# Scores and similarities in four 32-row groups, two pairs at once in a loop of two halves

### What is the reference?

```python
scores = einsum('bhqk,bhsk->bhqs', q, k) * scale        # 16 heads of width 8, S = 64
attn = softmax(where(causal, scores, -inf), axis=-1)
x = layernorm(x + einsum('hdv,bhsv->bsd', o_w, einsum('bhqs,bhsk->bhqk', attn, v)))
sim = einsum('bhnd,bhsd->bhns', xpos(q2), xpos(k2)) * decay_mask
ret = head_norm(einsum('bhns,bhsd->bhnd', sim, v2))
x = layernorm(x + ret * silu(x @ g_w.T + g_b) @ out_w.T + out_b)
gate = top 4 of sigmoid(x @ expert_sel.T), else 0
x = layernorm(x + einsum('nef,efv->nv', relu(einsum('nd,edf->nef', x, keys)) * gate[:, :, None], values))
```

### Which lines change?

Scores and similarities use four groups of 32 rows with four heads each, and a bank for each group, instead of two groups of 64 rows with eight heads. Both use the same four banks, A + R, one after the other, and the transposed probabilities go there too. The loop over four pairs becomes a loop over two halves of two pairs, so that an instruction of VectorE, GpSimd or ScalarE that took eight heads of one pair takes four heads of two pairs. The expansions on GpSimd, of the same shape in elements, are two a tile and layer instead of four. The list of expert blocks is written anew: the last two blocks of a tile move into the first half of the next turn. ScalarE does the root of the second norm before it writes out the values, and the gates are transposed into the bank M. In the diff, "..." also stands for removed lines of the loops, which are shown above.

```diff
+        BANKS = A + R
...
-        FILL = [("pair0", "scores", 0), ("pair0", "sims", 0), ("pair0", "ret", 0), ("pair0", "weighted", 1),
-                ("pair1", "scores", 1), ("pair1", "sims", 1), ("pair1", "ret", 1), ("pair1", "weighted", 0),
-                ("pair2", "scores", 1), ("pair2", "sims", 1), ("pair2", "ret", 1), ("pair2", "weighted", 0),
-                ("pair3", "scores", 1), ("pair3", "sims", 1), ("pair3", "ret", 1), ("pair3", "weighted", 0),
+        FILL = [("half0", "ret", 2),
+                ("half1", "scores", 2), ("half1", "sims", 2), ("half1", "probs", 1), ("half1", "ret", 1),
                 ("joint", "begin", 1), ("joint", "inverse", 1), ("joint", "project", 1),
-                ("joint", "variance", 1), ("joint", "late", 1), ("joint", "after", 1)]
+                ("joint", "variance", 1), ("joint", "late", 1), ("joint", "after", 1),
+                ("half0", "scores", 1), ("half0", "sims", 1)]
...
+        def tile_at(part_, step, f, g):
+            return g if part_ == "joint" or (part_, step) in (("half0", "scores"), ("half0", "sims")) else f
...
+            def weighted_values(h, values, weights, dst):
+                for j in range(2):
+                    for b in range(2):
+                        for e in range(2):
+                            for q in range(QUADS):
+                                last = mm(dst[32 * q:32 * q + 32, (2 * j + b) * S:(2 * j + b + 1) * S],
+                                          values[:, b, (2 * h + j) * QUADS + q, 2 * e:2 * e + 2, :],
+                                          weights(q, j, b, e), start=(e == 0), stop=(e == 1))
                 return last
+            def tokens(h, j, b):
+                first = ((2 * h + j) * 2 + b) * S
+                return slice(first, first + S)
+            def scores(h):
+                for j in range(2):
+                    for r in range(QUADS):
+                        rows = slice(32 * r, 32 * r + 32)
+                        for b in range(2):
+                            last = mm(BANKS[r][b * S:(b + 1) * S, j * HALF:(j + 1) * HALF],
+                                      qT[rows, tokens(h, j, b)],
+                                      k_exp[rows, h, :, (2 * j + b) * S:(2 * j + b + 1) * S], start=True, stop=True)
+                        if j == 1:
+                            last.then_inc(pe_scores, 1)
+            def similarities(h):
+                for j in range(2):
+                    for b in range(2):
+                        for r in range(QUADS):
+                            rows = slice(32 * r, 32 * r + 32)
+                            for h2 in range(2):
+                                last = mm(BANKS[r][h2 * S:(h2 + 1) * S, (2 * j + b) * P:(2 * j + b + 1) * P],
+                                          k2T[rows, tokens(h, j, b)],
+                                          q2_exp[rows, h, h2:HEADS4:2, (2 * j + b) * S:(2 * j + b + 1) * S],
+                                          start=True, stop=True)
+                            if j == 1 and b == 1:
+                                last.then_inc(pe_sim, 1)
...
+                for h in range(2):
+                    part_ = f"half{h}"
+                    if h == 0:
+                        if f is not None:
+                            pe.wait_ge(sel_exp, f + 1)
+                        if t is not None:
+                            pe.wait_ge(q2_mul, 2 * t + 2)
+                            pe.wait_ge(v2_set, 4 * t + 4)
+                    elif t is not None:
+                        pe.wait_ge(ret_set, 2 * t + 1)
+                    if a is not None:
+                        if h == 0:
                             wait_apart(pe, w_in, 16, qT_set, a + 1)
...
+                        else:
+                            pe.wait_ge(k_exp_set, 2 * a + 2)
+                            wait_apart(pe, w_in, 16, raw_set, 2 * a + 1)
+                        scores(h)
+                    if f is not None and h == 0:
+                        pe.wait_ge(gates_set, f + 1)
+                        tr(M[:, 0:P], gates[:, :, :], ident).then_inc(pe_gates, 1)
+                    fill(part_, "scores")
+                    if t is not None:
+                        if a is not None:
+                            pe.wait_ge(masked, 8 * a + 4 * h + 4)
+                        pe.wait_ge(k2_set, t + 1)
+                        wait_apart(pe, w_in, 16, q2_exp_set, 2 * t + h + 1)
+                        similarities(h)
+                    fill(part_, "sims")
+                    if g is not None and h == 0:
+                        from_experts(g, BLOCKS - 1)
+                    if t is not None and h == 0:
+                        if f is not None:
+                            pe.wait_ge(gatesT_set, f + 1)
                         mm(M[:, :], wgT, x1T[:, :], start=True, stop=True).then_inc(pe_gate, 1)
...
+                    if a is not None:
+                        for r in range(QUADS):
+                            if t is not None:
+                                pe.wait_ge(decayed, 8 * t + 4 * h + r + 1)
+                            pe.wait_ge(exp_set, 8 * a + 4 * h + r + 1)
                             for c in range(4):
...
+                                last = tr(BANKS[r][:, c * P:(c + 1) * P], probs[r][:, c * P:(c + 1) * P], ident)
                             last.then_inc(pe_probsT, 1)
...
+                    if g is not None and h == 0:
                         pe.wait_ge(yT_set, g + 2)
                         for c in range(PAIRS):
                             last = tr(HB[0][:, c * P:(c + 1) * P], yT[:, c * P:(c + 1) * P], ident)
                         last.then_inc(pe_ytok, 1)
+                    fill(part_, "probs")
                     if t is not None:
...
+                        pe.wait_ge(decayed, 8 * t + 4 * h + 4)
+                        if a is not None:
+                            pe.wait_ge(probsT_set, 8 * a + 4 * h + 3)
+                        weighted_values(h, v2_pad, lambda q, j, b, e: simT[q][
+                            :, (4 * j + 2 * b + e) * S:(4 * j + 2 * b + e + 1) * S], R[0]).then_inc(pe_ret, 1)
+                    if a is not None:
+                        pe.wait_ge(probsT_set, 8 * a + 4 * h + 4)
+                        weighted_values(h, v_pad, lambda q, j, b, e: probsT[q][
+                            :, (2 * j + e) * P + b * S:(2 * j + e) * P + (b + 1) * S], A[0]).then_inc(pe_attn, 1)
+                    if f is not None and h == 0:
                         hidden_of(f, 0)
...
+                    fill(part_, "ret")
...
                     run(x1T[:, :], A[1][:, :], ACT.Copy).then_inc(x1T_set, 1)
+                if f is not None:
+                    root(1, f)
                 if a is not None:
                     act.wait_ge(pe_v, a + 1)
                     values_out(A[0], v_pad, v_set)
-                if f is not None:
-                    root(1, f)
...
+                    run(gatesT[:, :], M[:, 0:P], ACT.Copy).then_inc(gatesT_set, 1)
+                for h in range(2):
+                    if a is not None:
+                        for r in range(QUADS):
+                            act.wait_ge(shifted, 8 * a + 4 * h + r + 1)
+                            run(probs[r][:, :], probs[r][:, :], ACT.Exp, scale=SCALE).then_inc(exp_set, 1)
+                    if f is not None and h == 0:
+                        act.wait_ge(x2T_set, f + 1)
+                        if g is not None:
+                            act.wait_ge(pe_hid, 16 * g + 16)
+                        run(x2T_hi[:, :], x2T[:, :], ACT.Copy).then_inc(x2T_split, 1)
+                    if g is not None and h == 0:
                         act.wait_ge(pe_y, 16 * g + 16)
                         run(yT[:, :], Y[:, :], ACT.Copy).then_inc(yT_set, 1)
...
+                    if t is not None and h == 0:
+                        act.wait_ge(pe_gate, t + 1)
+                        run(sw[:, :], M[:, :], ACT.Exp, scale=-1.0, bias=gb_neg[:, :]).then_inc(sw_exp, 1)
+                    if a is not None:
+                        for r in range(QUADS):
+                            act.wait_ge(pe_probsT, 8 * a + 4 * h + r + 1)
+                            run(probsT[r][:, :], BANKS[r][:, :], ACT.Copy).then_inc(probsT_set, 1)
...
+                def mask(h, r):
+                    n = 8 * a + 4 * h + r
+                    dve.wait_ge(pe_scores, n + 1)
+                    after(dve, sum_set, n - 3)
+                    v.tensor_tensor(seqs(probs[r][:, :]), seqs(BANKS[r][:, :]), over_seqs(causal),
+                                    ALU.add).then_inc(masked, 1)
+                def largest(h, r):
+                    dve.wait_ge(masked, 8 * a + 4 * h + r + 1)
+                    v.tensor_reduce(row_max[:, r, :], seqs(probs[r][:, :]), axis=AX.X,
+                                    op=ALU.max).then_inc(max_set, 1)
+                for h in range(2):
+                    part_ = f"half{h}"
+                    if a is not None:
```

(102 more changed lines are left out.)

101 lines of the change are left out of this document (22 added, 79 removed).

### Where does the old version spend its time?

The page is one execution under the profiler, slowest core; times in us unless marked ns, Lnnn a source line. Parts: engine busy times, 40 slices in busy tenths (PEclk is TensorE's granted clock), DMA queues, the critical chain, the costliest instruction groups (busy, mean ns, idle before and its releaser), DMA issues.

```text
span 1132.3 us, 23166 instructions
## 1 busy us (share of the span) xinstructions
PE 991.7 (88%) x8592; PEld 563.9 (50%) x8592; DVE 779.1 (69%) x1846; ACT 382.1 (34%) x851; POOL 465.0 (41%) x342
## 2 busy tenths in 40 slices
PE   4577798998989899898989989898989989898976
PEld 1244455464645455454545545454554646454543
DVE  1465777768686786868677777777677686867543
ACT  2343334233343423334343333334342333432100
POOL 4263634526162542627164362716345261623100
PEclk7588999999999999999999999999999999998978
DMA  4010441707053260706135170704417080532562
GB/s 159 1 30 1 99 82 37 153 18 170 0 127 61 65 123 28 160 9 140 38 83 104 30 157 9 159 19 106 81 41 147 16 171 0 118 60 58 104 126 44
DMA packets 59466, 88.76 MB, mean 78 GB/s; under 512 B 3376, under 2 KB 21936, under 8 KB 59184
## 3 DMA queue, kind: packets, MB, share of 16 engines
q1 hardware_dynamic: 59440, 88.41, 35.7%
HBM read 83.15 MB, written 5.24 MB: 78 GB/s over the span
## 4 chain that ended last, share of the span: by engine, by line
PE 57%; DVE 15%; POOL 9%; issue 9%; ACT 5%; DMA 3%; SPq 1%; DVEq 0%; POOLq 0%; ACTq 0%
PE expert_sum L353 14%; PE hid L339 6%; PE attn L457 5%; POOL q_exp L840 4%; PE attn L493 4%; PE attn L323 4%; PE hid L341 3%; PE hid L340 3%; PE ret L482 3%; PE ret L323 3%; DVE probs L778 2%; DVE hidden L675 2%; POOL probs L860 2%; DMA gate_bc<-gate_rows 2%; ACT v_pad L538 2%
## 5 line engine op out<-in xcount | busy, mean ns | idle before, releaser
L353 PE MATMUL expert_sum<-hidden,vals_sb 128*128 128x512 f32 x512 | 270.4, 610 | 32.3 <-DVE hidden L675 32.2
L675 DVE SCALAR_TENSOR_TENSOR hidden<-hid,gate_bc 128x512 f32<-128x512 f32 x256 | 174.9, 684 | 116.8 <-PE hid L341 106.0
L860 POOL TENSOR_TENSOR probs<-probs,row_max 128x512 f32<-128x512 f32 x128 | 133.4, 1043 | 243.8 <-DVE row_max L781 243.8
L840 POOL TENSOR_TENSOR k_exp<-kT,const 128x1024 f32<-128x1024 f32 x64 | 120.8, 1898 | 255.7 <-ACT kT L561 255.7
L597 ACT ACTIVATE probs<-probs 128x512 f32<-128x512 f32 x128 | 80.7, 630 | 256.5 <-POOL probs L860 256.5
L339 PE MATMUL hid<-x2T_hi,keys_hi 128*128 128x512 f32 x256 | 148.6, 580 | 0.8 <-DVE h_tok L801 0.8
L778 DVE TENSOR_TENSOR probs<-attn,const 128x512 f32<-128x512 f32 x128 | 87.4, 683 | 78.1 <-PE attn L457 78.1
L353 PEld LDWEIGHTS expert_sum<-hidden,vals_sb 128*128 128x128 f32 x512 | 94.1, 191 | 70.5 <-DVE hidden L675 43.4
L840 POOL TENSOR_TENSOR q_exp<-q2T,const 128x1024 f32<-128x1024 f32 x64 | 120.7, 1896 | 6.1 <-PE ret L482 4.9
L493 PE MATMUL attn<-const,probs 128*128 128x128 f32 x512 | 76.2, 287 | 41.0 <-ACT probs L597 41.0
L493 PEld LDWEIGHTS attn<-const,probs 128*128 128x128 f32 x512 | 60.1, 145 | 88.6 <-ACT probs L597 66.5
(11 more groups left out here) (105 smaller groups left out, 1321.7 us busy)
## 6 DMA issues: line engine op xcount, KB each, us to landing
gate_bc<-gate_rows SPq DMA_DIRECT2D x32, 1024.0 KB, 16.1
gate_bc<-gate_rows SPq DMA_DIRECT2D x64, 256.0 KB, 4.5
gate_bc<-gate_rows SPq DMA_DIRECT2D x32, 512.0 KB, 8.6
xT<-in_x_turned SPq DMA_DIRECT2D x16, 256.0 KB, 2.6
x_tok<-in_x SPq DMA_DIRECT2D x16, 256.0 KB, 3.0
cT<-in_ctx_turned SPq DMA_DIRECT2D x16, 256.0 KB, 2.7
out<-out_tok SPq DMA_DIRECT2D x16, 256.0 KB, 14.6
gate_bc<-in_keys SPq DMA_DIRECT2D x1, 1024.0 KB, 10.0
```

The source lines that it names most:

```text
L353: mm(Y[:, :], vals_sb[:, k, :], hidden[k % 2][:, :], start=(k == 0), stop=(k == BLOCKS - 1)).then_inc(pe_y, 1)
L675: v.scalar_tensor_tensor(out=hidden[k % 2][:, :], in0=HB[k % 2][:, :], scalar=0.0, in1=gate_bc[:, k, :], op0=ALU.max, op1=ALU.mult).then_i ...
L840: gp.tensor_tensor(dst[:, p % 2, :, :], heads, pick, ALU.mult).then_inc(done, 1)
L860: gp.tensor_tensor(s, s, top, ALU.subtract).then_inc(shifted, 1)
```

### How fast was the old version?

| | |
|---|---|
| median of 3 runs | 1133.95 us (1133.49 to 1134.45) |
| the profiled execution: time, span | 1134.06 us, 1132.3 us |
| TensorE (PE) busy | 991.7 us, 88% of the span |
| VectorE (DVE) busy | 779.1 us, 69% |
| GpSimd (POOL) busy | 465.0 us, 41% |
| ScalarE (ACT) busy | 382.1 us, 34% |
| chain that ended last, by engine | PE 57%, DVE 15%, POOL 9%, issue 9%, ACT 5%, DMA 3% |

### Did it help?

The kernel now needs 3.0% less time.

The changed kernel takes 1098.28 us (median of 4, 1096.46 to 1105.83) against 1134.2 us (4 runs); the ratio is 0.9699, 95% interval 0.9659 to 0.9738. The forecast was 1120 us: the direction was right, the gain of 36 us is more than twice the 14 us forecast. The profiled execution took 1105.83 us, the slowest of the four, with a span of 1104.0 us.

What follows compares the result with a forecast made beforehand. TensorE was taken to set the time in the steady loop, where savings turn into VectorE waits and gain about nothing. Roughly 8 us from the first turn and 6 us from the second led to 1120 us, range 1085 to 1152.

Steps and rivals of the forecast that it cites:

- TensorE's saving: Steady turn: shorter scores and similarities, with eight small tiles at work instead of four, take about 4 us off TensorE's work.
- The saved work turns into waits on VectorE: Steady turn: TensorE's saved work becomes waits on VectorE, whose work is unchanged, so the turn gains about nothing.
- The first half, forecast at 23 us: First half of the steady turn, walked through from the first mask: 23 us against 22 before, with TensorE waiting.
- VectorE's work: Both halves of the steady turn: sixteen VectorE operations of 0.68 us a half, claimed unchanged by the change.
- The six operations before the similarities: Each half: similarities share the scores' banks and wait for all four masks, six VectorE operations or 4.1 us.
- The waits of TensorE in the first half: First half: about 3 us before the similarities, 2.6 us for the last hidden block, 2 us at the end.
- The second norm's root: Steady turn: moving the second norm's root forward gives back 0.6 us.
- GpSimd's expansions: GpSimd: its expansions of 1.9 us halve in number, claimed to be mostly off the path.
- The first turns: First two turns, no expert blocks filling waits: two longer chains replace four, saving roughly 8 us, then 6 us.
- The other side: Case for a slower kernel: shared banks cost 2 us more over some 14 turns, giving 1148 us; slower 0.29.

### Why the prediction had the direction and not the size

**The main cause.** The largest part of the gain is TensorE's shorter work. Scores and similarities on four groups of 32 rows keep eight parts of the array at work, and their time falls to about half: 1.05 and 1.13 us for two pairs, against 2.04 and 2.08 where the kernel before ran them unbroken. With that part alone undone, and all the rest of the change kept, the steady turn went from 62.45 back to 65.14 us (65.10 before the change) and the kernel took 1151.6 us, 1.0141 of the time before, where the whole change takes 0.9699. Up to 1.4 us a turn of that loss is the experiment's own, because its first product of each stage stayed at 32 rows and the mixing costs time; without these 22 us in sixteen tiles 1151.6 would be about 1130, against 1135.8 us of the kernel before beside it. So the shorter work is worth between 1.3 and 2.7 us a turn. The closer order on VectorE (0.88 us) and the earlier root on ScalarE (1.03 us), each undone alone, come next. The three are more than the 2.65 us gained, because the rest of the change costs something: with all three undone the turn took 67.54 us and the kernel 1193.3 us. The Trainium skill, TensorEngine Tiling (Array Packing), section Tiling Modes, counts four tiles of 64 x 64 and eight of 32 x 64, and says that changing the mode drains the engine; the 1.05 us of scores a half, against 2.04 before, agree with the first, and the 0.59 us between the first product of 32 rows and the one of 64 in another bank agrees with the second.

**TensorE's saving, forecast as about 4 us a turn.** Right in kind: estimated were 0.5 us of scores and 0.65 us of similarities a pair, 1.0 and 1.3 us a half, measured 1.05 and 1.13. The sum was too small by its own rows: two of the four pairs take the longer of the two score times that it names, which makes 5.2 us. Measured from start to start, scores and similarities fell from 9.3 to 4.4 us a turn. Busy time fell by more, 7.3 us a turn. (The two marks by which the forecast put a turn at about 65 us are not quite the same step; the same transposes start at 428.62 and 689.03 us, which makes 65.10, and nothing hung on it.)

**"The saved work turns into waits on VectorE", so that the steady turn gains nothing.** This step failed. 4.7 of the 7.3 us became waits, 2.65 us did not: the turn fell from 65.10 to 62.45 us. The first half, forecast at 23 us, took 20.60; the second, forecast to stay about as it was, lost 0.62 us (21.49 to 20.87, with the joint part's first expert block). The forecast took one engine to be the path of a half. The path changes sides: VectorE waits for scores and similarities in the second half, TensorE waits for masks in the first and for hidden blocks in both, and a saving shows only where its engine is waited for. In the first half, similarities made 0.41 us longer on TensorE did not show at all. In the second, with the slower products of 64 rows, VectorE waited 0.99 us longer for scores and as much for similarities, and the half grew by 1.99 us. One more maximum on VectorE showed in both, 0.59 and 0.61 us.

**VectorE's work, called unchanged at sixteen operations of 0.68 us.** The mis-sized term. 0.68 us is how long an operation lasts; two that do not depend on each other start 0.60 us apart, and one that waits for its predecessor 0.72 us after it. The change puts another bank's mask between a mask and its maximum, and VectorE's busy time fell from 48.26 to 46.65 us a turn, 0.64 us of it by that order. With each maximum directly behind its mask again the turn took 63.33 us. The six operations before the similarities, forecast at 4.1 us, took 3.71 (503.35 to 507.06). The waits of TensorE in the first half were 2.29, 1.81 and 1.18 us, where about 3, 2.6 and 2 were forecast, and the half took 20.6 us instead of 23. By these rows, sixteen times 0.08 us would be 1.3 of the 2.4 us by which it was shorter; another 0.44 is the first mask, which starts 1.98 us after the first scores and not 2.42 as before; the rest is not traced to a row. The Trainium skill, VectorE: DVE Perf Modes, section The DRAIN you can't avoid, reports, for eight copies in a row, that a semaphore after each costs nothing extra; here an operation that waits for the one in front starts 0.12 us later than one that does not, and the measurement decides.

**The second norm's root, forecast at 0.6 us a turn.** The joint part did shorten by 0.59 us; with the root alone put back it was 22.00 us, so the move is worth 1.03 us and other parts of the change take 0.44 us of it.

**GpSimd's expansions, called mostly off the path.** In the kernel before, TensorE waited 0.78 us a turn for one of them (the second expansion of the queries):

```profile
589.86 0.65 PE L323 MATMUL attn<-probsT,v_pad 128*32 128x64 f32 x32 [0.78 <-POOL q_exp L840]
```

With the change no product of TensorE in the loop waits for GpSimd. A part of the 1.45 us that the first half gained may be this; no run put the old expansions back alone, so its worth is not shown.

**The first turns, forecast at 14 us: 8 in the first and 6 in the second, from two longer chains of masks, exponentials and transposes in place of four.** The sum came near, 13.1 us in the first three turns, but by luck: the first turn gave 11.55 us, the second lost 2.16 and the third gave 3.67. In the first turn the reason holds in part. From its first scores to the copy of its reciprocals it took 39.7 us before and 27.2 with the change; with only the 64 rows put back it still took 32.9, so 6.8 us come without the shorter products, and the other 5.7 go with them or with the mixing of row groups in that run. In the second turn the 6 us did not come. Its two halves ran at a granted clock of 0.66, where the whole turn before had 0.86, and it took 49.3 us, against 44.5 to 45.8 in the runs with the order or the root put back or the added maximum.

**The other side, 2 us more a turn from shared banks.** It lay closer than its place in the forecast: with the shorter products, the closer order and the earlier root all undone the turn is 67.54 us, 2.44 us above before, of which up to 1.4 us may be the experiment's own.

### What carries over to other kernels?

On a path that passes from engine to engine, work taken off the busiest engine is worth neither all of itself nor nothing: here scores and similarities got 5 us a turn shorter, that was worth 1.3 to 2.7 us, and only undoing the part told how much. Ask for each stretch of the loop which engine waits for which; a saving shows where somebody waits for it. Price an engine's queue by the distance between starts in the trace, not by the length of one operation, and put independent operations between those that depend on each other. A change of several parts can hold losses that its gain covers, so each part is worth undoing by itself; and an experiment that undoes a part can bring a cost of its own, here up to 1.4 us a turn, which has to be taken off.

### What did the runs show of the hardware?

The granted clock was 1.00 in every window of the steady loop read before and fell in most turns after. The change leaves longer waits to TensorE; in another turn, behind the same wait of 2.46 us, the expert sum took 1.26 us instead of 1.13 and the products of the similarities started 0.21 instead of 0.11 us apart, half the pace: the lower of the two levels, 1.2 instead of 2.4 GHz. That second half took 21.89 instead of 20.87 us, with a mean clock of 0.92 (its window, and two lines of TensorE):

```profile
584.42:606.31 21.89, 19.25 (x277) 12.50 (x277) 14.52 (x24) 6.39 (x12) 4.17 (x4) 0.92 0.29 59
...
590.46 1.26 PE L387 MATMUL expert_sum<-hidden,vals_sb 128*128 128x512 f32 x2 [2.46 <-DVE hidden L699]
591.65 0.49 PE L357 MATMUL attn<-q_exp,k2T 32*64 32x128 f32 x4
```

Other turns with the same waits kept the full clock; what decides it is open. The falls also raised the times of the experiments by more than their shortest turns say, so the parts were sized by the shortest turns. A fall does not always show: with the root put back, first halves of 20.60 us are found at a mean clock of 1.00 and of 0.92.

The fourth turn, the first of the loop, has a gap of 3.94 us between the two halves of one product with nothing to wait for, and the turn before it one of 3.50 us:

```profile
135.69 0.70 PE L344 MATMUL attn<-k_exp,qT 32*64 32x256 f32 x4 [3.50 <-issue]
...
201.74 1.22 PE L387 MATMUL expert_sum<-hidden,vals_sb 128*128 128x512 f32 x1 [3.94 <-issue]
```

The kernel before has no such gap. All six experiments have these two long halves (25 to 28 us). The change has 10128 instead of 8592 records of products; whether the gaps are the fetching of instructions was not tried.

Score products of row groups that stand later in the list started 0.05 us after the first, beside earlier ones that had not started: with 256 columns, the order of issue alone did not keep parts of the array apart. With the 128 columns of the similarities it did so in part: the later groups began 0.52 us after the first (251.01 and 251.53 us).
